# State-space region of a fused audio tower: from chunks of sequences with one scan to quarters of positions with four scans

## The diff under test

Columns are grouped by position instead of by sequence from the first norm's last product to the second norm's scaling. The normalised `ln2` is written position-major; a quarter `q` is 8 positions x 64 sequences, has its own scan of 512 columns, and its own chain of output product, sum, centring, square, variance, root, reciprocal and scaling. The variances of one quarter (512 columns) are laid as four blocks of 128 columns on 128 partitions, so the root, the reciprocal and the comparison (fused with the product) work on 128 x 128 per quarter, and four narrow products with the constant `first_of` spread them again. `bz` is made by ScalarE, the copy back after the scan is gone, and the sum with the output bias is one VectorE instruction that reads PSUM. The products of GpSimd are cut to `h_beta`, issued without a wait. The last addition into `h` reads the position-major result. The router's first part and its Gelu stand ahead of `twice` on ScalarE, the activation tables are loaded by explicit calls, and the spread takes four products of 128 columns.

```diff
     return [
...
         ("mean", np.full((P, P), 1.0 / P)),
-        ("first", np.broadcast_to((row == 0)[:, None], (P, P))),
+        ("first_of", (p[:, None, None] == T * q[None, :, None]) * np.ones((1, 1, P))),
         ("half", p[:, None] // 64 == np.arange(2)[None]),
...
         ("odd", (p[:, None] // 32) % 2 == np.arange(2)[None]),
...
         ar = new_arena()
...
         l2_bb = keep.take(1)
-        gsig, scanned, with_in = [ar.take(CH) for _ in range(NCH)], ar.take(TOK), ar.take(TOK)
+        gsig, y, y_centred = [ar.take(CH) for _ in range(NCH)], ar.take(TOK), ar.take(TOK)
         h_beta = ar.take(TOK)
...
 
...
             ins.then_inc(*did("turned"))
...
             pe.wait_ge(*after("turned_read"))
-            for n in range(2):
-                for e in range(E2):
-                    ins = pe.matmul(ps[:, (4 * n + e) * B:(4 * n + e + 1) * B], C("pick", e * P, (e + 1) * P),
-                                    r_t[:, n * B:(n + 1) * B], start=True, stop=True)
+            for e in range(E2):
+                ins = pe.matmul(ps.rearrange("p (n e b) -> p n e b", n=2, b=B)[:, :, e, :], C("pick", e * P, (e + 1) * P),
+                                r_t.rearrange("p (n b) -> p n b", b=B), start=True, stop=True)
             ins.then_inc(*did("spread"))
...
             rows = (W("sp_in_b", 0, D), W("sp_in_b", 2 * D, 3 * D), W("sp_out_b"), W("tq_b"), W("tv_b"), W("tp_b"))
...
             a.wait_ge(*after("h"))
...
             a.activation(r_h, bank("scalar", "h")[:, 0:B], ACT.Gelu, bias=W("router_b1")).then_inc(*did("gelu"))
+        def biases_scalar(a):
             a.wait_ge(*after("biases"))
...
             a.activation(routed_bias, bank("scalar", "biases")[:, 0:6 * B], ACT.Copy).then_inc(*did("biases_read"))
...
             v.wait_ge(*after("turned"))
...
             v.tensor_copy(r_t[0:4, :], bank("vector", "turned")[0:4, 0:2 * B]).then_inc(*did("turned_read"))
+        def spread_vector(v):
             v.wait_ge(*after("spread"))
...
         l2_norm = Norm("ln", h, ln2, centred, squares)
-        l2_out = Norm("on", with_in, None, centred, squares, "y")
+        l2_out = Norm("on", y, None, y_centred, squares, "y")
         pool_norm = Norm("pn", h, ln2, centred, squares, "h_new")
...
         def state_tensor(pe):
-            def inputs(c):
+            def inputs(q):
                 for n, r in ((1, "g_sig"), (0, "bz")):
-                    mm(pe, f"in{n}{c}", f"{r}{c}", [f"ln.n{c}"], [(W("l2_in", n * D, (n + 1) * D), part(ln2, c))])
+                    mm(pe, f"in{n}{q}", f"{r}{q}", ["ln.n3"], [(W("l2_in", n * D, (n + 1) * D), part(ln2, q))])
 
...
                 ps = fill(pe, f"pn.var{c}", f"pn.twice{c}")
...
             l2_norm.mean(pe, 2)
...
             l2_norm.mean(pe, 3)
-            l2_norm.variance(pe, 1)
-            l2_norm.variance(pe, 2)
-            inputs(0)
-            l2_norm.variance(pe, 3)
             for c in range(1, NCH):
-                inputs(c)
-            for c in range(NCH):
...
-                pe.matmul(ps, C("first")[rows, :], stats[rows, :], start=True, stop=True).then_inc(*did(f"wide{c}"))
+                l2_norm.variance(pe, c)
+            for q in range(NCH):
+                inputs(q)
+            def out(q):
+                mm(pe, f"out{q}", f"y{q}", [f"scan{q}"], [(W("l2_out"), part(hscan, q))])
+            def stat(q):
+                ps = fill(pe, f"var{q}", f"on.rstd{q}")
+                pe.wait_ge(*after(f"on.square{q}"))
+                for j in range(4):
+                    ins = pe.matmul(ps[32 * j:32 * j + 32, 0:P], C("mean", 0, 32), part(squares, q)[:, j * P:(j + 1) * P], start=True, stop=True)
+                ins.then_inc(*did(f"var{q}"))
+            def wide(q):
+                ps = fill(pe, f"wide{q}", f"on.n{q}")
+                pe.wait_ge(*after(f"on.rstd{q}"))
+                for j in range(4):
+                    ins = pe.matmul(ps[:, j * P:(j + 1) * P], C("first_of", j * P, (j + 1) * P), part_of_stats(q), start=True, stop=True)
+                ins.then_inc(*did(f"wide{q}"))
+            out(0)
+            out(1)
+            l2_out.mean(pe, 0)
+            out(2)
+            l2_out.mean(pe, 1)
+            out(3)
+            l2_out.mean(pe, 2)
+            stat(0)
+            l2_out.mean(pe, 3)
+            stat(1)
+            wide(0)
+            stat(2)
+            wide(1)
+            stat(3)
+            wide(2)
+            wide(3)
             for c in range(NCH):
...
                 if c:
...
             route_tensor(pe)
...
         def state_vector(v):
-            def bz_of(c):
-                v.wait_ge(*after(f"in0{c}"))
...
-                v.tensor_tensor(part(with_in, c), part(with_in, c), bank("vector", f"out{c}"), ALU.add).then_inc(*did(f"y{c}"))
+            def ga_of(q):
+                v.wait_ge(*after(f"g_sig{q}"))
+                v.wait_ge(*last())
+                v.tensor_scalar(by_place(ga, q)[:, :, 1:B], gsig[q].rearrange("p (t b) -> p t b", b=B)[:, :, 1:B], W("l2_A"), None,
+                                ALU.mult).then_inc(*did(f"ga{q}"))
+            def scan(q):
+                v.wait_ge(*after(f"bz{q}"))
+                v.wait_ge(*last())
+                v.tensor_tensor_scan(part(hscan, q), part(ga, q), part(bz, q), 0.0, ALU.mult, ALU.add).then_inc(*did(f"scan{q}"))
+            def out(q):
+                v.wait_ge(*after(f"out{q}"))
+                v.wait_ge(*last())
+                v.scalar_tensor_tensor(out=part(y, q), in0=bank("vector", f"out{q}"), scalar=W("l2_b_out"), in1=part(ln2, q),
+                                       op0=ALU.add, op1=ALU.add).then_inc(*did(f"y{q}"))
+            def rstd(q):
+                s = part_of_stats(q)
+                v.wait_ge(*after(f"std{q}"))
+                v.wait_ge(*last())
+                v.reciprocal(s, s).then_inc(*did(f"reciprocal{q}"))
+                v.wait_ge(*last())
+                v.scalar_tensor_tensor(out=s, in0=bank("vector", f"var{q}")[:, 0:P], scalar=2.0 ** 128 * WIDE ** 2 / P, in1=s,
+                                       op0=ALU.is_lt, op1=ALU.mult).then_inc(*did(f"on.rstd{q}"))
+            def scaled(q):
+                v.wait_ge(*after(f"wide{q}"))
+                v.wait_ge(*last())
+                v.scalar_tensor_tensor(out=part(y_centred, q), in0=part(y_centred, q), scalar=WIDE, in1=bank("vector", f"wide{q}"),
+                                       op0=ALU.mult, op1=ALU.mult).then_inc(*did(f"on.n{q}"))
 
             def add(c):
-                v.wait_ge(*after(f"wide{c}"))
-                v.wait_ge(*last())
-                v.scalar_tensor_tensor(out=part(centred, c), in0=part(centred, c), scalar=WIDE, in1=bank("vector", f"wide{c}"),
-                                       op0=ALU.mult, op1=ALU.mult).then_inc(*did(f"on.n{c}"))
                 v.wait_ge(*after(f"h_beta{c}"))
                 v.wait_ge(*last())
-                v.scalar_tensor_tensor(out=part(h, c), in0=part(centred, c), scalar=W("l2_gamma"), in1=part(h_beta, c),
+                v.scalar_tensor_tensor(out=HB(part(h, c)), in0=pos_major(y_centred, c), scalar=W("l2_gamma"), in1=HB(part(h_beta, c)),
                                        op0=ALU.mult, op1=ALU.add).then_inc(*did(f"h_new{c}"))
...
             def pooled(c):
+                v.wait_ge(*after(f"pn.n{c}"))
                 v.wait_ge(*last())
...
 
...
                 v.wait_ge(*last())
...
             v.tensor_tensor(l2_bb, W("l2_bin", 0, 1), W("l2_B"), ALU.mult).then_inc(*did("bias_b"))
+            v.wait_ge(*last())
+            v.memset(ga.rearrange("p (t b) -> p t b", b=B)[:, :, 0:1], 0.0).then_inc(*did("starts"))
+            v.wait_ge(*last())
+            v.memset(r_t, 0.0).then_inc(*did("zeroed"))
             for c in range(NCH):
...
             for c in range(NCH):
-                l2_norm.apply(v, c)
-            for c in range(NCH):
...
-            v.memset(r_t, 0.0).then_inc(*did("zeroed"))
+                v.wait_ge(*after(f"ln.rstd{c}"))
+                v.wait_ge(*last())
+                v.tensor_tensor(pos_major(ln2, c), HB(part(centred, c)), HB(part(squares, c)), ALU.mult).then_inc(*did(f"ln.n{c}"))
+            ga_of(0)
+            scan(0)
+            ga_of(1)
+            scan(1)
             out(0)
+            ga_of(2)
+            scan(2)
             out(1)
             l2_out.centre(v, 0)
+            ga_of(3)
+            scan(3)
             out(2)
             l2_out.centre(v, 1)
+            rstd(0)
             out(3)
             l2_out.centre(v, 2)
+            rstd(1)
+            scaled(0)
             l2_out.centre(v, 3)
-            v.wait_ge(*after("var"))
-            v.wait_ge(*last())
...
-            v.tensor_tensor(stats, stats, fits, ALU.mult).then_inc(*did("rstd"))
+            rstd(2)
+            scaled(1)
+            rstd(3)
+            scaled(2)
+            scaled(3)
             add(0)
...
             pool_norm.centre(v, 0)
...
             pool_norm.centre(v, 1)
...
```

(76 more changed lines are left out.)

## The program it belongs to

```python
def _L2_attn_ref(x, W_in, b_in, W_out, b_out, A, B, gamma, beta):   # x = _layernorm(h)
    zg = jnp.einsum('tbd,ed->tbe', x, W_in) + b_in
    z, g = jnp.split(zg, 2, axis=-1)
    g = jax.nn.sigmoid(g)
    Bz = B * z
    gA = g * A
    def step(prev, inp):
        ga_t, bz_t = inp
        curr = ga_t * prev + bz_t
        return (curr, curr)
    h0 = jnp.zeros((x.shape[1], x.shape[2]), dtype=x.dtype)
    _, h = jax.lax.scan(step, h0, (gA, Bz))          # over the first axis, 64 long
    out = jnp.einsum('tbd,ed->tbe', h, W_out) + b_out
    return _layernorm(x + out, gamma, beta)
...
h = h + _L2_attn_ref(_layernorm(h, axis=-1), ...)
h = h + _L2_ffn_ref(_layernorm(h, axis=-1), ...)     # x below is _layernorm(h)
...
def _L2_ffn_ref(x, ...):
    pooled = x.mean(axis=1)
    h = jax.nn.gelu(pooled @ router_w1.T + router_b1, approximate=False)
    route = jax.nn.softmax(h @ router_w2.T + router_b2, axis=-1)
    idx_s = jnp.argmax(route[:, :K], axis=-1)
    idx_t = jnp.argmax(route[:, K:], axis=-1)
    xn = _ln(x, norm_s_w, norm_s_b)                  # a second norm of the same x
    ...
```

## Baseline

| | |
|---|---|
| time, median of 3 runs | 1236.28 us (1233.22 to 1237.52) |
| the profiled execution: time, span | 1234.78 us, 1232.9 us |
| PE busy | 956.0 us (78%) |
| DVE busy | 662.0 us (54%) |
| ACT busy | 495.4 us (40%) |
| POOL busy | 177.1 us (14%) |
| mean granted TensorE clock | 0.914 |

### Profiler output for the unedited kernel

One profiled execution on the slowest core, in us unless ns is written; L12 is line 12 of the kernel. 1 busy time (PEld: TensorE's weight loads), 2 busy tenths in 40 slices (PEclk: granted clock), 3 DMA queues, 4 the chain that ended last, 5 costly groups with the idle time before them and its releaser, 6 DMA issues.

```text
span 1232.9 us, 34584 instructions
## 1 busy us (share of the span) xinstructions
PE 956.0 (78%) x15156; PEld 562.0 (46%) x15156; DVE 662.0 (54%) x1142; ACT 495.4 (40%) x756; POOL 177.1 (14%) x133
## 2 busy tenths in 40 slices
PE   0198988947888867897889997655898989669777
PEld 0034444434466633554557995213444444333444
DVE  7233544543555535887572223555577675633763
ACT  0063633413522236776543441335223333325743
POOL 6500000000000000212062216400001110100220
PEclk9998998977999979899789999866899999969899
DMA  8150000000000000000522751100000000000001
GB/s 362 34 215 3 3 3 3 3 3 2 1 5 4 5 1 1 4 3 3 201 71 81 215 166 54 37 1 0 1 2 2 2 2 2 2 1 1 2 2 35
DMA packets 24708, 47.33 MB, mean 38 GB/s; under 512 B 2288, under 2 KB 19056, under 8 KB 22896
## 3 DMA queue, kind: packets, MB, share of 16 engines
q1 hardware_dynamic: 19776, 30.94, 6.9%
q0 software_dynamic: 4784, 14.20, 3.8%
HBM read 37.53 MB, written 7.60 MB: 37 GB/s over the span
## 4 chain that ended last, share of the span: by engine, by line
PE 54%; DVE 20%; ACT 13%; issue 6%; POOL 3%; DMA 1%; ACTq 0%; DVEq 0%; SPq 0%; POOLq 0%
PE psum L555 10%; PE psum L873 6%; PE psum L2231 5%; PE psum L1237 4%; PE psum L1550 3%; PE psum L1559 3%; PE psum L2254 2%; PE psum L490 2%; PE psum L807 2%; PE psum L765 2%; PE psum L962 2%; PE psum L1523 2%; POOL arena L1879 2%; PE psum L712 2%; ACT att L1258 1%
## 5 line engine op out<-in xcount | busy, mean ns | idle before, releaser
L749 POOL TENSOR_TENSOR att<-att,cs 128x1024 f32<-128x1024 f32 x14 | 26.5, 1894 | 695.7 <-DVE att L742 688.7
L555 PE MATMUL psum<-xa,wt 128*128 128x512 f32 (+1 forms) x208 | 102.0, 625 | 9.4 <-SPq L377 4.2
L873 PE MATMUL psum<-xa,wt 128*128 128x512 f32 x192 | 100.3, 638 | 7.7 <-DVE arena L1018 7.0
L1237 PE MATMUL psum<-att,wt 128*32 128x64 f32 x3072 | 56.8, 221 | 19.1 <-DVE att L1265 9.7
L2231 PE MATMUL psum<-arena,wt 128*128 128x512 f32 x128 | 62.3, 632 | 6.4 <-DVE arena L2297 6.4
L555 PEld LDWEIGHTS psum<-xa,wt 128*128 128x128 f32 x208 | 37.9, 196 | 49.3 <-issue 36.2
L1237 PEld LDWEIGHTS psum<-att,wt 128*32 128x32 f32 x3072 | 46.2, 110 | 30.5 <-DVE att L1280 15.0
L1258 ACT ACTIVATE att<-psum 128x128 f32<-128x128 f32 x96 | 26.6, 278 | 75.8 <-PE psum L1237 72.8
L1114 ACT ACTIVATE arena<-psum,cs 128x512 f32<-128x512 f32 x64 | 44.0, 687 | 31.9 <-PE psum L873 27.3
L648 PE MATMUL psum<-cs,arena 128*128 128x128 f32 x16 | 4.4, 433 | 57.6 <-DMA arena<-in_x,arena 57.6
L873 PEld LDWEIGHTS psum<-xa,wt 128*128 128x128 f32 x192 | 32.6, 193 | 33.7 <-issue 20.0
(11 more groups left out here) (379 smaller groups left out, 2113.9 us busy)
## 6 DMA issues: line engine op xcount, KB each, us to landing
arena<-in_x SPq DMA_DIRECT2D x8, 1024.0 KB, 7.4
wt<-in_w SPq DMA_DIRECT2D x3, 2048.0 KB, 11.7
wt<-in_w SPq DMA_DIRECT2D x1, 3592.0 KB, 19.1
slots_in<-arena SPq DMA_DIRECT2D x1, 2432.0 KB, 11.0
slots_out<-arena SPq DMA_DIRECT2D x19, 128.0 KB, 1.9
arena<-slots_in SPq DMA_DIRECT2D x15, 128.0 KB, 4.3
wt<-in_w SPq DMA_DIRECT2D x1, 1792.0 KB, 9.8
out<-arena SPq DMA_DIRECT2D x4, 256.0 KB, 2.3
```

The source lines that it names most:

```text
L555: ins = pe.matmul(ps[0:m, 0:rhs.shape[-1]] if len(rhs.shape) == 2 else ps[0:m, :].rearrange("p (a b) -> p a b", b=rhs.shape[-1]), lhs, rhs ...
L749: g.tensor_tensor(at.vz.rearrange("p (n x d) -> p n x d", x=2, d=16), at.vt.rearrange("p (n d) -> p n d", d=16).unsqueeze(2).to_broadcast( ...
L873: pe.matmul(ps, W(name, f * P, (f + 1) * P), part(xa, c), start=True, stop=True).then_inc(*did(f"{name}{c}.{f}"))
L1237: ins = pe.matmul(banks[g, u][j:j + 32, m * B:(m + 1) * B], W(w, k * 256 + m * P + j, k * 256 + m * P + j + 32), src[:, k * B:(k + 1) * B] ...
```

## Forecast, written ahead of the run

No single engine was taken as the limit, but a chain hopping between VectorE, ScalarE and TensorE. Savings of 9, 5 and 1.8 us made 15.8 us; 2.5 us given back left 13.3 us, so 1223 us, range 1216 to 1230.

## On the chip

Faster: a run takes 0.97% less time than it did.

The changed kernel takes 1223.87 us (median of 4 runs, 1221.28 to 1226.92) against 1236.45 us of the kernel before in its runs: 0.9903 of it, 95% interval 0.9874 to 0.9933. The profiled execution took 1221.28 us, its span is 1219.5 us instead of 1232.9 us, 13.4 us less.

The account below looks back on a forecast made before the run.

Parts of the forecast that it names:

- The quarters: From the last first-norm product to the second logarithms: 51.0 us becomes 42 us, 9 us less.
- Gelu ahead of the second logarithms: In the router: Gelu's 7.2 us wait shrinks, its table load lying beside about 2.4 us of other work; 5 us less.
- Four spread products: In the router's spread: eight passes instead of sixteen halve 3.65 us, 1.8 us less.
- Input products: At the start of the changed stretch: eight products of about 0.99 us come first, 7.9 us.
- The statistics: After the input products: VectorE is the limit with about 16.3 us of work, plus 6 us waiting for narrow statistics products.
- The pooled norm: At the stretch's end: twelve ScalarE operations of 0.70 us and a lead-in of 3.5 us, about 12 us.
- The slow products: Some new short products run at the after-idling rate (four passes 3.75 us, not 1.98); with larger constants, 2.5 us given back.
- The strongest way to a slower kernel: In the quarters: serial narrow-product groups plus strided losses, then about 1240 us; slower given 0.03.
- The strided losses: In the slower case: strided normalisations and additions lose 0.4 us each.
- The serial queue: In the slower case: in-order VectorE makes eight narrow-product groups serial, 2.5 us each on the path, 14 us more than allowed.

## Afterwards

### Why the prediction was right in sum and wrong in its parts

The forecast was 1223 us, 13.3 us less; 1223.87 us were measured, 12.6 us less. That the sum came out was luck. In the profiled executions the changed state-space stage shrank by 8.1 us; the stage behind it (the routed experts, here the next stage), which the change does not touch and the forecast did not count, shrank by 6.8 us; and the last stage grew by 1.3 us. So the main causes are two: the router's part, with which alone the changed stage lost 6.3 us, and stops of TensorE of 4.4 us in the next stage that are gone, with a higher granted clock there. The quarters, which were to give most, gave about 2 us.

**Gelu ahead of the second logarithms: right.** The forecast was 5 us less, since the load of Gelu's table would lie beside other work. From the pooled norm's last exponential to the start of Gelu it was 7.2 us (843.78 to 851.00) and is 3.15 us (841.73 to 844.88), 4.1 us less: the table load at 841.75 lies beside VectorE's last products and sums.

**Four spread products: right.** The forecast was 1.8 us less for spreading the router's choice with eight TensorE passes instead of sixteen; the sixteen took 3.65 us, the eight take 2.05 us. With these two parts alone the stage fell from 83.3 to 77.0 us: the router's part is the largest gain in the changed stage.

**The quarters: the step that failed.** Quarters with four scans were forecast to give 9 us, 51.0 us to 42, from the last normalised product to the pooled norm's end, of which 2.5 us were given back for slow products. It became 48.9 us, 2.1 us less; with the quarters alone the whole stage lost 2.4 us. Four terms were mis-sized:

- Input products: 7.9 us were counted for eight; with the first output product, the first sum stood behind 9.83 us. TensorE had idled 4.78 us before them. The granted clock was 0.57 from 793 to 797 us, mostly the lower of its two levels (1.2 of 2.4 GHz), and 1.00 behind; with TensorE kept busy by needless products it was 1.00 from the start and the same stretch took 8.1 us, 1.7 us less.
- The statistics: VectorE was busy for 16.9 us as counted, but the stretch took 24.2 us, so 7.3 us of waits and gaps where 6 were allowed.
- The pooled norm: twelve ScalarE operations were laid back to back, 8.4 us with a lead-in of 3.5 us. Its operations took 8.1 us, but the stretch 14.8 us. Even in the kernel before, the first square began at 832.90 and the last exponential ended at 843.76, 10.9 us: the waits between the operations were there to be read. The additions that read position-major data also take 1.09 us each instead of 0.75 us.
- The slow products, for which 2.5 us were given back: the first stretch alone lost 1.7 us to the clock. In the other two the clock was 0.52 from 814 to 821 us and 0.50 from 828.2 to 834.2 us, and four groups of products there stand on the chain of waits for 9.7 us (2.05, 2.02, 3.75 and 1.87). Groups of these forms took 1.10, 1.13, 1.98 and 1.10 us at full clock in these traces, 5.3 us together. So the lower clock cost there up to 4.4 us, an estimate from these rows, and about 6 us in all.

How the shortfall of the last two stretches divides between the clock and the order of the queues is not shown: where needless products kept TensorE busy, they stood on the chain themselves for 2.77 and 3.41 us, and the stretches took 23.7 and 14.8 us.

**Not foreseen: the next stage.** It gave 6.8 us. In the kernel before, TensorE stops twice there, for 2.44 and 1.95 us on the chain of waits, amid groups of tiny products, with nothing to wait for that the profile shows. The stops sit at fixed places in the instruction stream: they stayed behind the same product when the stage began 10.6 us later, and moved on by eight products when eight passes were taken away ahead. With forty passes more ahead, as in the change, they are gone. That is 4.4 of the 6.8 us. The rest goes with the granted clock, 0.91 before and 0.94 after; VectorE's busy time is 151.22 us in both. In the two kernels, old and new, whose next stage was started late by needless GpSimd additions, the granted clock was 0.92 in both: 230.7 us with the two stops and 227.1 us without, 3.6 us apart. Less the stops on its chain, the next stage of all eight kernels follows the clock: 225.5 us at 0.94, 226.0 at 0.93, 226.3 to 227.1 at 0.92, and 227.3 to 227.9 at 0.91. What sets the clock from one execution to the next stays open.

That it is the loading of instructions is very likely and not shown outright. Of TensorE's recorded instructions, weight loads and semaphore instructions included, 28172 and 28428 stand ahead of the two stops in each of the four kernels with the old scan. The stop with the needless products has 25100 ahead of it, and two stops in the last stage (0.91 us there, 1.25 us with the quarters alone) have 30220: these counts lie whole multiples of 256 apart. A packet of 0.02 MB of the instruction queue moves shortly ahead of the restarts; in the kernel before, started late, one moves at 1084.2 and TensorE goes on at 1087.00. The Trainium skill, "Runtime: NRT & Kernel Launch", section Instruction fetch mechanics, says that each engine's instructions stream in blocks of 16 KiB, 256 instructions, and that crossing a block is mostly hidden; the distances agree, and these stops, if they are that, are crossings of 0.9 to 2.4 us that were not hidden. The count alone does not make a stop: in the changed kernel, 28172 and 28428 fall amid tiny products too, and TensorE goes on. No run put needless TensorE instructions into the kernel before ahead of these groups, which would have been the test.

The moved buffers do not explain it: with the larger constants alone the kernel took 1236.54 us, and its next stage 232.0 us. Why the last stage takes 140.0 to 140.3 us in all four kernels with quarters and 138.7 to 138.9 us in the other four stays open; a stop of TensorE stands on its chain in two of the four, not in the changed kernel. The medians' 12.6 us can't be split as the profiled execution's 13.4 us are, since the other runs have no trace.

The strongest way to a slower kernel was named as a serial VectorE queue (14 us more) and 0.4 us lost on each strided normalisation and addition, 1240 us in all. The strided losses came, 0.34 us on each of the four normalisations and four additions. The serial queue hardly did: the waits of the statistics were 1.3 us longer than allowed. In all the quarters fell 4.4 us short of the 6.5 us that were allowed for them, where 17 us were needed.

### What to carry to other kernels

When a chain is cut into quarters, count the hops of the new chain from the old trace with their waits, and its products at the clock that they will find after a pause, not only the busy times: here 9 us of expected gain became 2 us, while moving one activation ahead of eight others gave 4 us at once. Compare stages that the change doesn't touch before crediting it with the whole gain: here forty more TensorE passes went with the loss of two stops in code far behind.

### What the runs showed of the hardware

VectorE's tensor-tensor product with a strided result (elements 256 bytes apart) took 1.03 us and not 0.69 us, and an addition with a strided operand 1.09 us and not 0.75 us. The lines are of the kernel after, then of the kernel before; behind the bar stand the busy time in us and the mean of one in ns:

```profile
L2112 DVE TENSOR_TENSOR ln<-att 128x512 f32<-128x512 f32 x2 | 2.1, 1028 | 1.0 <-ACT att L519 1.0
L2088 DVE SCALAR_TENSOR_TENSOR h<-arena,vec 128x512 f32<-128x512 f32 x4 | 4.4, 1094 | 0.4
```

```profile
L530 DVE TENSOR_TENSOR ln<-att 128x512 f32<-128x512 f32 x6 | 4.2, 692 | 3.2 <-ACT att L519 2.8
L2057 DVE SCALAR_TENSOR_TENSOR h<-att,vec,arena 128x512 f32<-128x512 f32 x4 | 3.0, 751 | 0.4
```

A tensor-scalar with a strided result had taken 0.67 us in the kernel before when GpSimd was done. The Trainium skill, "SBUF — State Buffer", section Door 1: The DMA port swizzle, says that each access to a new 16-byte line pays a penalty; the first two numbers agree, the third does not. The tensor-scalar also took 1.00 to 1.10 us while GpSimd worked, and tensor-tensor 0.69 us all the same.

TensorE stopped for 0.9 to 2.4 us amid groups of 32-column products with nothing to wait for that the profile shows, at places whose counts of TensorE instructions from the start lie multiples of 256 apart, and not at every such place.
